# A fused attention and feed-forward layer on eight cores: the first layernorm chain in two halves, all own scales and the expert split on VectorE

## The diff under test

The own rows' statistics and root are done in two halves of two tiles, one for each transfer; ScalarE makes the root (Ln, Exp) of each half, and of the other rows too, where VectorE made it before. All four own scales and the expert split ("split" 4) move to VectorE; two of the other rows' scales are on ScalarE. The list of the prologue is in another order, with ScalarE's split of the first weights (which was ahead of its scale of tile 1) behind the turns. The warm turns lie elsewhere. The new step "exhigh" and its two helpers occur in no list and emit nothing.

```diff
-HOLD = ((2, 4), (4, 4), (5, 4), (6, 2), (7, 1))
+HOLD = ((2, 4), (3, 3), (5, 4), (6, 1), (7, 1), (8, 2), (9, 1), (10, 1))
...
-    ("norm", 0, 0, None), ("split", 4, 0, "pool"), ("scale", 0, 0, "dve"), ("split", 0, 0, "pool"), ("scale", 0, 1, "act"),
-    ("scale", 0, 2, "dve"), ("scale", 0, 3, "dve"), ("xturn", 0, 0, 3), ("xturn", 0, 1, 5), ("xturn", 0, 2, 1), ("xturn", 0, 3, 4),
-    ("own", 0, 3, "pool"), ("warm", 0, 0, 0), ("warm", 0, 1, 2), ("norm", 0, 1, None), ("warm", 0, 2, 0), ("expert", 0, 0, 3),
-    ("own", 0, 0, "pool"), ("scale", 0, 4, "dve"), ("split", 5, 0, "pool"), ("warm", 0, 3, 0), ("scale", 0, 5, "act"), ("expert", 0, 1, 4),
-    ("expert", 0, 2, 1), ("scale", 0, 7, "dve"), ("scale", 0, 6, "act"), ("own", 0, 1, "pool"), ("split", 5, 1, "pool"),
-    ("expert", 0, 3, 7), ("qk", 0, 2, 6), ("qk", 0, 0, 5), ("xturn", 0, 4, 4), ("xturn", 0, 5, 1), ("split", 5, 2, "pool"),
-    ("own", 0, 2, "act"), ("split", 2, 0, "dve"), ("split", 5, 3, "dve"), ("up", 0, 0, 3), ("up", 0, 1, 7), ("qk", 0, 1, 1),
-    ("hid", 0, 0, None), ("hid", 0, 1, None), ("up", 0, 2, 5), ("up", 0, 3, 7), ("hid", 0, 2, None), ("hid", 0, 3, None), ("up", 1, 0, 6),
-    ("split", 1, 0, "pool"), ("v", 0, 0, 4), ("v", 0, 1, 5), ("split", 6, 0, "pool"), ("scores", 0, 0, None), ("exp", 0, 0, None),
-    ("v", 0, 2, 7), ("v", 0, 3, 4), ("scores", 0, 1, None), ("weights", 1, 0, None), ("exp", 0, 1, None), ("up", 1, 1, 6),
...
+    ("norm", 0, 0, None), ("scale", 0, 0, "dve"), ("scale", 0, 1, "dve"), ("root", 0, 1, None), ("scale", 0, 2, "dve"),
+    ("scale", 0, 3, "dve"), ("split", 4, 0, "dve"), ("warm", 0, 0, 1), ("warm", 0, 1, 0), ("xturn", 0, 0, 3), ("xturn", 0, 1, 6),
+    ("xturn", 0, 2, 1), ("xturn", 0, 3, 4), ("warm", 0, 2, 0), ("warm", 0, 3, 5), ("expert", 0, 0, 3), ("split", 0, 0, "pool"),
+    ("own", 0, 2, "pool"), ("own", 0, 0, "act"), ("split", 5, 0, "pool"), ("norm", 0, 1, None), ("expert", 0, 1, 4), ("expert", 0, 2, 3),
+    ("scale", 0, 7, "dve"), ("scale", 0, 6, "dve"), ("split", 5, 1, "dve"), ("expert", 0, 3, 7), ("scale", 0, 4, "act"),
+    ("scale", 0, 5, "act"), ("split", 2, 0, "pool"), ("qk", 0, 2, 6), ("qk", 0, 0, 5), ("own", 0, 3, "pool"), ("xturn", 0, 4, 4),
+    ("xturn", 0, 5, 1), ("split", 5, 2, "dve"), ("split", 5, 3, "pool"), ("up", 0, 0, 3), ("up", 0, 1, 7), ("own", 0, 1, "pool"),
+    ("hid", 0, 0, None), ("qk", 0, 1, 1), ("up", 0, 2, 5), ("hid", 0, 1, None), ("hid", 0, 2, None), ("up", 0, 3, 3), ("hid", 0, 3, None),
+    ("split", 6, 0, "pool"), ("v", 0, 0, 4), ("up", 1, 0, 6), ("v", 0, 1, 7), ("exp", 0, 0, None), ("scores", 0, 0, None),
...
-        def own_log():
-            return tmp[:, 0:QT], guess[:, 0:QT]
-
-        def own_deviations(dve, link):
-            ts = slice(0, QT)
-            h, t, s, made = (bank(SMALL_BANK, n * NT, QT) for n in range(4))
-            g = own_log()[1]
+        CHAINS = (slice(0, 2), slice(2, QT), slice(QT, NT))
+
+        def half_of_variance(dve, link, c):
+            ts = CHAINS[c]
+            h = bank(SMALL_BANK, 4 * c * NT, ts.stop - ts.start)
             link(dve.tensor_scalar(h, moments[:, ts, 1], EPS, -0.5, ALU.add, ALU.mult))
-            dve.wait_ge(s_root, 2)
+
+        def deviations_with_act(dve, link, c):
+
+            ts = CHAINS[c]
+            h, t, u, made = (bank(SMALL_BANK, (4 * c + n) * NT, ts.stop - ts.start) for n in range(4))
+            g = guess[:, ts]
+            dve.wait_ge(s_root, 2 * c + 2)
             link(dve.tensor_tensor(t, h, g, ALU.mult))
-            link(dve.tensor_tensor(s, t, g, ALU.mult))
-            dve.scalar_tensor_tensor(out=made, in0=s, scalar=1.5, in1=g, op0=ALU.add, op1=ALU.mult)
-            dve.scalar_tensor_tensor(out=rstd[:, ts], in0=s, scalar=1.5, in1=g, op0=ALU.add, op1=ALU.mult).then_inc(s_rstd, 1)
-            dve.wait_ge(s_rstd, 1)
-            dve.scalar_tensor_tensor(out=offset[:, ts], in0=made, scalar=-1.0, in1=moments[:, ts, 0], op0=ALU.mult, op1=ALU.mult).then_inc(s_offset, 1)
-
-        def deviations_by_dve(dve, link, half):
-
-            ts = slice(half * QT, half * QT + QT)
-            h, t, s, u, again, made, var = (bank(SMALL_BANK, (7 * half + n) * NT, QT) for n in range(7))
-            g, s2, r = guess[:, ts], tmp[:, ts], tmp2[:, ts]
-            dve.tensor_scalar(h, moments[:, ts, 1], EPS, -0.5, ALU.add, ALU.mult)
-            link(dve.tensor_scalar(var, moments[:, ts, 1], EPS, None, ALU.add))
-            link(dve.tensor_scalar(g.bitcast(I32), var.bitcast(I32), -0.5, RSQRT_GUESS, ALU.mult, ALU.add))
-            link(dve.tensor_tensor(t, h, g, ALU.mult))
-            dve.tensor_tensor(s, t, g, ALU.mult)
-            link(dve.tensor_tensor(s2, t, g, ALU.mult))
-            link(dve.scalar_tensor_tensor(out=u, in0=s, scalar=5.0 / 3.0, in1=s2, op0=ALU.add, op1=ALU.mult))
-            link(dve.scalar_tensor_tensor(out=r, in0=u, scalar=1.25, in1=g, op0=ALU.add, op1=ALU.mult))
-            link(dve.scalar_tensor_tensor(out=again, in0=h, scalar=1.5 ** 3, in1=r, op0=ALU.mult, op1=ALU.mult))
-            link(dve.tensor_tensor(u, again, r, ALU.mult))
-            dve.scalar_tensor_tensor(out=made, in0=u, scalar=1.5 ** 2, in1=r, op0=ALU.add, op1=ALU.mult)
-            dve.scalar_tensor_tensor(out=rstd[:, ts], in0=u, scalar=1.5 ** 2, in1=r, op0=ALU.add, op1=ALU.mult).then_inc(s_rstd, 1)
-            dve.wait_ge(s_rstd, half + 1)
+            link(dve.tensor_tensor(u, t, g, ALU.mult))
+            dve.scalar_tensor_tensor(out=made, in0=u, scalar=1.5, in1=g, op0=ALU.add, op1=ALU.mult)
+            dve.scalar_tensor_tensor(out=rstd[:, ts], in0=u, scalar=1.5, in1=g, op0=ALU.add, op1=ALU.mult).then_inc(s_rstd, 1)
+            dve.wait_ge(s_rstd, c + 1)
             dve.scalar_tensor_tensor(out=offset[:, ts], in0=made, scalar=-1.0, in1=moments[:, ts, 0], op0=ALU.mult, op1=ALU.mult).then_inc(s_offset, 1)
 
...
-                elif (kind, i) == ("norm", 0):
-                    log, root = own_log()
+                elif kind == "norm":
                     act.wait_ge(s_bias, 2)
-                    act.wait_ge(s_moments, 1)
-                    act.activation(log, moments[:, 0:QT, 1], ACT.Ln, bias=root_bias[:, 0:1], scale=LN_SCALE).then_inc(s_root, 1)
-                    act.wait_ge(s_root, 1)
-                    act.activation(root, log, ACT.Exp, bias=root_bias[:, 1:2], scale=-0.5).then_inc(s_root, 1)
+                    for c in (0, 1) if i == 0 else (2,):
+                        ts = CHAINS[c]
+                        act.wait_ge(s_moments, c + 1)
+                        act.activation(tmp[:, ts], moments[:, ts, 1], ACT.Ln, bias=root_bias[:, 0:1], scale=LN_SCALE).then_inc(s_root, 1)
+                        act.wait_ge(s_root, 2 * c + 1)
+                        act.activation(guess[:, ts], tmp[:, ts], ACT.Exp, bias=root_bias[:, 1:2], scale=-0.5).then_inc(s_root, 1)
                 elif kind == "scale" and where == "act":
 
-                    act.wait_ge(s_offset, i // QT + 1)
+                    act.wait_ge(s_offset, i // 2 + 1 if i < QT else 3)
                     act.activation(xn_tile(i), x_tile(i), ACT.Identity, bias=offset[:, i:i + 1], scale=rstd[:, i:i + 1]).then_inc(s_xn_act, 1)
...
-                if kind == "norm":
-
-                    for t in range(i * QT, i * QT + QT):
-                        if t < QT:
-                            dve.wait_ge(s_own[t // 2], 16)
-                        elif t == QT:
-                            dve.wait_ge(s_others, 2 * 16)
+                if (kind, i) == ("norm", 0):
+                    for a in range(2):
+                        dve.wait_ge(s_own[a], 16)
+                        for t in (2 * a, 2 * a + 1):
+                            statistics(x_tile(t), t)
+                        if a == 0:
+                            take_moments(0, 2)
+                            dve.wait_ge(s_moments, 1)
+                            half_of_variance(dve, link, 0)
+                    deviations_with_act(dve, link, 0)
+                    take_moments(2, QT)
+                    dve.wait_ge(s_moments, 2)
+                    half_of_variance(dve, link, 1)
+                elif kind == "root":
+                    deviations_with_act(dve, link, 1)
+                elif kind == "norm":
+                    dve.wait_ge(s_others, 2 * 16)
+                    for t in range(QT, NT):
                         statistics(x_tile(t), t)
-                    take_moments(i * QT, i * QT + QT)
-                    dve.wait_ge(s_moments, i + 1)
-                    if i == 0:
-                        own_deviations(dve, link)
-                    else:
-                        deviations_by_dve(dve, link, i)
+                    take_moments(QT, NT)
+                    dve.wait_ge(s_moments, 3)
+                    half_of_variance(dve, link, 2)
+                    deviations_with_act(dve, link, 2)
```

(59 more changed lines are left out.)

## What the kernel has to compute

```python
# x: (4, 1024, 256) f32; 16 heads of 128; INTER 1024; 8 experts
xn = layernorm(x)                                  # no gain, eps 1e-5
q, k, v = (heads(xn @ W) for W in (Wq, Wk, Wv))
probs = softmax(causal(q @ k.T * 128 ** -0.5))
attn = merge(probs @ v) @ Wo
weights = top_k(xn @ gate_w, 2).values.sum(-1)     # the two largest gate logits
shared = square(relu(xn @ up_w)) @ down_w
y = shared + (xn @ expert_weight) * weights
out = x + attn + (y - mean(y)) * rsqrt(var(y) + eps) * gamma + beta
```

## Where the time went without the edit

| | |
|---|---|
| time, median of 3 runs | 296.79 us (295.96 to 298.21) |
| the profiled execution | 296.12 us |
| span of its slowest core (core 3) | 294.3 us |
| spans of cores 0 to 7 | 290.7, 293.2, 291.4, 294.3, 291.9, 293.6, 294.1, 294.0 us |
| busy on core 3 | TensorE 286.5 (97%), VectorE 217.5 (74%), ScalarE 187.1 (64%), GpSimd 168.6 (57%) |
| chain that ended last, by engine | TensorE 87%, SyncE's queue 4%, DMA 4%, ScalarE 2%, issue 1% |

### One profiled run, no edit

One profiled execution on the slowest core, in us unless ns is written; L12 is line 12 of the kernel. 1 busy time (PEld: TensorE's weight loads), 2 busy tenths in 40 slices (PEclk: granted clock), 3 DMA queues, 4 the chain that ended last, 5 costly groups with the idle time before them and its releaser, 6 DMA issues.

```text
span 294.3 us, 5468 instructions; the slowest of 8 cores (290.7 to 294.3 us)
## 1 busy us (share of the span) xinstructions
PE 286.5 (97%) x1811; PEld 260.8 (89%) x1811; DVE 217.5 (74%) x486; ACT 187.1 (64%) x390; POOL 168.6 (57%) x185
## 2 busy tenths in 40 slices
PE   7699999999999999999999999999999999999995
PEld 7599999898989898989899898989898989898994
DVE  3686583666889588877977787778686878586784
ACT  2467855654766766576757585858575847576752
POOL 1646875594295968286836684486638562737010
PEclk9899999999999999999999999999999999999999
DMA  6918212443363536245533545263525251516101
GB/s 159 267 32 214 101 37 69 106 112 88 93 166 105 145 95 158 88 123 129 147 106 100 149 127 126 68 184 101 145 63 158 72 139 39 128 40 162 37 2 71
DMA packets 24572, 32.75 MB, mean 111 GB/s; under 512 B 4576, under 2 KB 21088, under 8 KB 24416
## 3 DMA queue, kind: packets, MB, share of 16 engines
q1 hardware_dynamic: 22304, 25.06, 32.2%
q0 software_dynamic: 2240, 7.34, 9.6%
HBM read 12.20 MB, written 0.52 MB: 43 GB/s over the span
## 4 chain that ended last, share of the span: by engine, by line
PE 87%; SPq 4%; DMA 4%; ACT 2%; issue 1%; POOL 0%; DVE 0%; DVEq 0%; ACTq 0%
PE ps L567 84%; SPq L466 4%; DMA w_raw_or_others<-w 3%; PE ps L712 2%; DMA xq_eg_or_moved<-blocks_or_down_raw 1%; ACT up_or_pT L736 1%; PE ps L678 1%; ACT prob_or_up_raw L822 1%; PE ps L593 1%; POOL up_or_pT L497 0%; DVE acc_y L1004 0%; SPq L436 0%; ACT w_hi L736 0%; ACT acc_y L782 0%; DVEq L156 0%
## 5 line engine op out<-in xcount | busy, mean ns | idle before, releaser
L497 POOL TENSOR_TENSOR up_or_pT<-xq_eg_or_moved,up_or_pT 128x512 fp32r<-128x512 f32 (+2 forms) x42 | 41.8, 1021 | 34.0 <-ACT up_or_pT L736 33.9
L497 POOL TENSOR_TENSOR w_lo<-w_raw_or_others,w_hi 128x512 fp32r<-128x512 f32 x31 | 40.1, 1297 | 33.2 <-ACT w_hi L736 33.1
L822 ACT ACTIVATE prob_or_up_raw<-ps,neg_max 128x256 f32<-128x256 f32 (+1 forms) x64 | 50.6, 791 | 11.0 <-DVE neg_max L961 10.9
L961 DVE CUSTOM_DVE_ANT_0 ps<-ps,mask 128x256 f32<-128x256 f32 (+1 forms) x64 | 52.4, 836 | 5.8 <-PE ps L567 4.8
L497 POOL TENSOR_TENSOR up_or_pT<-down_or_moved,up_or_pT 128x512 fp32r<-128x512 f32 (+2 forms) x42 | 42.1, 1017 | 17.8 <-ACT up_or_pT L736 17.6
L736 ACT ACTIVATE qk_hi<-ps 128x512 fp32r<-128x512 f32 x48 | 28.7, 597 | 29.8 <-PE ps L567 28.5
L916 DVE TENSOR_TENSOR qk_lo<-ps,qk_hi 128x512 fp32r<-128x512 f32 x32 | 22.0, 691 | 26.1 <-ACT qk_hi L736 26.1
L567 PE MATMUL ps<-w_lo,xT_hi 128*128 128x256 f32 x128 | 37.4, 292 | 0.0
L567 PE MATMUL ps<-xT_hi,w_hi 128*128 128x512 f32 x92 | 36.4, 396 | 0.0
L567 PE MATMUL ps<-w_hi,xT_lo 128*128 128x256 f32 x128 | 36.3, 284 | 0.0
L567 PE MATMUL ps<-xT_hi,w_lo 128*128 128x512 f32 x92 | 36.2, 394 | 0.0
(11 more groups left out here) (140 smaller groups left out, 642.7 us busy)
## 6 DMA issues: line engine op xcount, KB each, us to landing
xq_eg_or_moved<-blocks_or_down_raw SPq DMA_DIRECT2D x128, 80.0 KB, 2.3
down_or_moved<-blocks_or_relu SPq DMA_DIRECT2D x112, 80.0 KB, 2.1
w_raw_or_others<-w POOLq DMA_DIRECT2D x28, 256.0 KB, 3.5
w_raw_or_others<-w SPq DMA_DIRECT2D x4, 256.0 KB, 7.8
prob_or_up_raw<-up_w SPq DMA_DIRECT2D x2, 512.0 KB, 10.1
blocks_or_down_raw<-down_w SPq DMA_DIRECT2D x1, 1024.0 KB, 7.1
acc_y<-x_own SPq DMA_DIRECT2D x2, 256.0 KB, 3.7
w_raw_or_others<-x SPq DMA_DIRECT2D x2, 256.0 KB, 8.3
```

Of the source, the lines that this page charges most:

```text
L497: return pool.tensor_tensor(dst, raw, high.bitcast(F32), ALU.subtract)
L822: act.activation(prob_at(i), sc_cols(i), ACT.Exp, bias=neg_max[:, at:at + 1], scale=-1.0, accum_out=prob_sum[:, at:at + 1]).then_inc(s_exp, 1)
L961: dve.tensor_tensor_reduce(out=sc_cols(i), in0=sc_cols(i), in1=mask[:, S - 2 * P * (i + 1):S], scale=1.0, scalar=MASKED, op0=ALU.add, op1= ...
```

## Forecast, written ahead of the run

The slowest of eight cores, TensorE-bound, sets the end. Gains of 1.1 and 1.7 us, partly given back by the other rows, leave 2.3: 296.8 - 2.3 = 294.5 us; forecast 294.7 us, range 293.0 to 296.8.

## Timing with the edit

Run time went down by 0.62%.

| | before | after |
|---|---|---|
| time, median | 297.19 us (295.96 to 298.21, 7 runs) | 295.03 us (294.5 to 295.53, 7 runs) |
| ratio, 95% interval | | 0.9938 (0.9919 to 0.9958) |
| the profiled execution | 296.12 us | 295.44 us |
| its slowest core | core 3, 294.3 us | core 5, 293.6 us |
| all cores | 290.7 to 294.3 us | 291.8 to 293.6 us |

The change makes the kernel 0.6% faster, and in the profiled executions it narrows the cores: the fastest became slower and the slowest faster.

A forecast was written before the change was run, and what follows sets the result against it.

The forecast's parts named there:

- the opening sets the end: Before TensorE's first long matmul stretch: the slowest core's early loss sets the end; closing it brings 2.3 us.
- the hole on core 3: Opening, core 3: TensorE stood 2.26 us before turning the second tile, its clock fell to 0.59, experts took 4.88 us.
- The first expert at 10.9 us and the experts at full clock: Opening: first expert at 10.9 instead of 11.98 us (1.1 us); if the clock holds, experts gain another 1.7 us.
- The first up matmul at 18.0 us: End of the opening: first up matmul at 18.0 us, 2.3 us earlier, after the other rows' path gives some back.
- the other rows' statistics: Opening, other rows' path: their statistics can start about 1 us before their 13.03 us.
- What TensorE gains before its first long stretch should arrive at the end: Whole span of the slowest core: TensorE is busy 97% of it, so the early gain, 2.3 us, reaches the end.
- a starved TensorE between 15 and 25 us: Rival: later splits and expert reads on VectorE cost more than the hole, about 298.5 us; slower by over 1%: 0.07.
- cores without the hole may lose up to 1 us: Cores like core 0: they gain nothing and may lose up to 1 us, but don't set the end.
- The sum: Whole kernel: 296.8 less 2.3 us gained at the first up matmul gives 294.5 us; forecast 294.7 us.

## Review

### Why the prediction was right on the time, and wrong in one step

**Main cause.** The kernel is faster because the second own tile's scale no longer stands on ScalarE behind two weight splits, one of which waits for its transfer. With that scale and the expert split put back into the kernel after, all else kept, the time went to 1.002 of the kernel before (296.41 us, 1.0005 to 1.0036), where the unedited kernel after has 0.9968 of it (294.85 us, 0.9956 to 0.9981; another chip, each beside its own runs of the kernel before): about 1.5 us of 296. With the expert split alone put back it was 0.9983 (0.9968 to 0.9998), so by this estimate roughly 1.1 of the 1.5 us belong to the scale and 0.4 to the split, the latter not settled beyond its interval. The rest of the change costs about 0.2% by itself, which is what stands over 1 with both put back, and the scale moved alone in the kernel before shows no gain (0.9992, 0.9973 to 1.001): the scale is needed for the gain and does not make it alone. The own chain in halves, the change's most visible part, gave nothing: in one piece again, the kernel took 294.77 us against 294.85.

**That the opening sets the end: right, but not alone.** The prediction took the hole on core 3 (2.26 us of waiting, then a clock at 0.59) as what set the slowest core. It did on cores 3, 5 and 7, whose clock fell. But core 6, at 294.1 us only 0.2 us behind, had a shorter hole (1.77 us) and no fall of the clock; it had lost 1.2 us later, most of it near 64 us, where TensorE stood 0.92 us because ScalarE waited for moved blocks (attention weights that a DMA brings) ahead of two exps. That wait was in the trace, and the prediction has no term for it. With ScalarE's copies of these blocks moved behind an exp in the kernel before, it vanished from all cores, and the time stayed (295.69 against 295.62 us); in its profile the hole then held the slowest core. With the scale alone moved, the hole vanished and the time stayed as well (0.9992 of before, 0.9973 to 1.001). Both together gave 0.9984 (0.9972 to 0.9997). The fall of the clock did not go by the length of the wait alone: core 7 stood only 0.92 us before tile 1's turn, and its granted clock from 12 to 15 us was 0.56, where core 6 had 1.00. Filling the hole in the kernel before with turns that nobody reads kept the clock up and brought the latest first up matmul to 18.4 us, but gave no gain beyond noise (1.0013, 0.9989 to 1.0036); so what the clock alone is worth stays open.

**The first expert at 10.9 us and the experts at full clock: right in kind, the start 0.4 us late.** On the slowest core of after it came at 11.29 us and took 3.40 us (3.2 forecast), against 11.98 and 4.88; on all cores it came between 9.85 and 11.29, and none fell in clock there. Part of this is the split: 0.70 us on VectorE, 1.31 us on GpSimd before. The Trainium skill, "GPSIMD Engine Reference", section "Engine selection", puts GpSimd at about half of VectorE's speed for operations with two inputs; these two rows agree.

**The first up matmul at 18.0 us: right.** It came at 18.17 us on the slowest core, 2.1 us earlier, though the other rows' statistics began only 0.3 us earlier (12.71 against 13.03 us) and not 1 us. This needed more than the scale: with the scale alone moved in the old order TensorE waited 0.91 us for the expert split and up to 0.8 us for the other rows' last scale, and the latest core's first up matmul stood at 18.9 us.

**"What TensorE gains before its first long stretch should arrive at the end": the step that failed.** The slowest core gained 2.1 us at the first up matmul and 0.7 us at its end. The new order behind that point takes 65.2 to 66.1 us to the first output addition, where the old takes 64.6 to 65.0 on cores without the wait near 64 us: 0.9 us between the two slowest cores, and 0.5 us more behind that addition, the cause of which stays open. With the old order put back behind the first expert, six of eight cores took 64.6 to 64.8 us again; with the new one, when the kernel after was profiled again on another chip and no clock fell in that stretch, it was 65.2 to 66.1 (mean 65.4). The prediction named a starved TensorE between 15 and 25 us only as its rival; the loss came behind that stretch too and far smaller, in pieces of 0.1 to 0.3 us. That cores without the hole may lose up to 1 us was about right: the shortest span of a core in the profiles went from 290.7 to 291.8 us.

**The sum.** Forecast 294.7 us, measured 295.03 (ratio 0.9938, 0.9919 to 0.9958). That it came so close is in good part luck. The sum took 2.3 us off at the opening and let them arrive at the end; in the profiled executions only 0.7 us did (294.3 to 293.6 us on the slowest core). The medians lie 2.2 us apart because the kernel before took 297.19 us in that comparison, 1.1 us more than in its profiled execution. In a second comparison of the two kernels, on another chip, it took 295.62 us; the forecast's step of 2.1 us (296.8 to 294.7) from there gives 293.5, and the kernel after took 294.85. Two things stand in no term of the sum: 0.7 us more in the late order, and the wait of 0.92 us near 64 us, which met two other cores than the slowest.

**The size depends on the kernel before.** In that second comparison, beside 295.62 us, the gain is 0.32%, half of 0.62%, while the kernel after takes 294.85 us there and 295.03 us in the first comparison. It is the kernel before that varies, by 1.6 us. In its first profile three of eight cores had a mean clock of 0.994 or less; over 77 executions of it on three other chips 13% of the cores had. That fits transfers that come late on more cores there; why they did was not tried. The mark is not a clean one, since a later and shallower fall lowers the mean clock too (in the profile after, the second die had 0.994 to 0.995 and no fall at the opening).

### What to carry to other kernels

Where eight cores end together, compare the cores and not only the slowest: mark two or three points that all pass, and see which stretch differs on which core. A single wait removed may show nothing when another holds the next slowest core, so judge a part by taking it out of the finished change too. An engine that walks one fixed list should not have the work of the critical path behind a step that waits for a transfer that this work doesn't need; and a gain at the start is kept only if the next chain (here the other rows' scales) moves with it.

### What was not expected of the hardware

In the profile after, all four cores of the second die had a granted clock of 0.81 from about 25 to between 30 and 31 us while TensorE was busy throughout, those of the first die 1.00. Cores 5 and 0 of after in that stretch (the granted clock is the third value from the end):

```profile
26.00:30.00 4.00, 4.00 (x32) 4.00 (x32) 0.69 (x1) 3.16 (x5) 3.30 (x3) 0.81 0.56 177
```

```profile
26.00:30.00 4.00, 4.00 (x36) 4.00 (x35) 0.69 (x1) 3.15 (x5) 3.24 (x3) 1.00 0.53 101
```

It is neither of the two levels, came with no idle time before it, and no core of the profile before has it. Those cores took 65.8 to 66.1 us from the first up matmul to the first addition, those of the first die 65.2 to 65.6; but in a second profile of the same kernel, where no core had the 0.81 there, one core took 66.05 us too, so what it cost is not shown. The Trainium skill, "TensorE: Matmul & The Clock Gate", section "Seeing it yourself", tells of a current limit that takes a whole die to 13/16 (0.81) when three of its cores run dense matmuls, and holds it while the load lasts. The level and the whole die agree with the trace; the duration does not, since it ended after about 6 us with the load unchanged, and here the measurement decides.
